# One test for narrow targets ahead of the first sweep, a node product table in seven steps, and a final update bank by bank

## The chip, the cores and the metric

The kernel runs on one core of a Trainium2 chip. The metric is the device time of one execution in microseconds. Five engines work side by side, each with its own instruction stream: TensorE (PE, with its weight loads as PEld), VectorE (DVE), ScalarE (ACT), GpSimd (POOL) and SyncE (SP), which only issues DMAs here. They meet at semaphores. TensorE writes PSUM, which has eight banks of 512 float32 columns.

## The reference, cut to what matters

The reference is a four-layer graph network on 3125 nodes with 16 features and 103125 edges, sorted by target. Each layer gathers by edge, sums by node, adds to the node features and normalises.

```python
x = _layernorm(x + _L0_gnn_ref(...))   # mean of edge features by target node
x = _layernorm(x + _L1_gnn_ref(...))   # two relational layers, 8 relations: 16 -> 32 -> 16
x = _layernorm(x + _L2_gnn_ref(...))   # hyperbolic messages, 230 relations
x = _layernorm(x + _L3_gnn_ref(...))   # below

# layer 3
m = einsum('ei,ej,ijh->eh', x[col], edge_attr, W_msg_tp) * c1
m = silu(m) @ W_msg_lin * c2
agg = segment_sum(m, row)
u = einsum('ni,nh,ihk->nk', x, agg, W_upd_tp) * c3
u = silu(u) @ W_upd_lin * c2
out = x + u
```

## The kernel before, in words

Nodes are 25 windows of 128; edges are 806 tiles of 128, in 62 groups of 13 tiles. The work is four sweeps over the groups, with node work between them: `l0` sums edge features (layer 0), `l1a` and `l1b` are the two halves of layer 1, `l2` is layer 2. Then comes `last_layer`, the sweep of layer 3, and the final update. Each sweep is written as two peeled groups, a loop of 30 or 29 passes with two groups each, and at times two tail groups (`pairs`).

Targets are sorted, so a tile mostly touches two neighbouring blocks of nodes. The setup works out whether all tiles are that narrow and leaves the flag in `narrow`, read into a register on DVE and on PE. Each sweep has a near form and a wide one. The near form of `l0` lies in `near_first` (DVE, L1018 to L1187) and `near_group` (PE), the wide one in `wide_first` and `wide_group`; `messages` on DVE and `scatter` on PE choose for `l1a` and `l1b`. So DVE and PE each pass four tests `If(narrow)`: for `l0`, `l1a` and `l1b`, each with its near code, its wide code right behind it and common code after both; and one ahead of `l2`, behind which all that is left of the network (`rest_of_network`) stands twice. The near path jumps over the wide code at the end of each. What comes right behind each jump: after `l0`, PE's closing product (L1691), for which DVE's copy L1394 waits; after `l1a`, DVE's tick L1428, for which PE's transposes L1850 wait; after `l1b`, DVE's L1444 and then the means L1427, for which PE's L1886 waits. After `l2` the near code simply runs on into the tick L1513.

In `l2` ScalarE asks for the square-root table ahead of time (`ask_root`, L784): one activation into `warm`, which waits on a semaphore for the one before.

Ahead of layer 3 the table of node products is made. PE transposes the 25 windows of `xc` into PSUM (L1922, 3200 columns on 16 partitions), DVE copies all of it to `nodeT` (L1549), and PE multiplies 49 overlapping windows of nodes by `wz_sb`, 16 rows by 128 columns (L1930), in two rounds of 28 and 21, both into the PSUM columns from 0 on. Each round is split in three bf16 parts of full width: ACT copies the high part (L812), DVE subtracts it into `z_rest` (L1553), ACT copies the middle part (L814), DVE subtracts again for the low part (L1556). Round two on PE waits until DVE's L1553 has read round one. When both are done, PE clears a bank, ACT builds the first one-hots (L836) and the sweep begins.

The final update goes through four sets of 100 rows. For each, DVE ticks PE (L1636), PE makes 4 banks of products (L2005, 2048 columns), DVE waits for all four, multiplies by the sums (L1637) and adds up by 16 (L1641), and ticks again. PE and DVE take turns. Then ACT applies silu (L741), PE transposes (L2010) and multiplies (L2014), and DVE normalises and gives the output away (L1644 to L1661).

On DVE `link` gives each instruction a semaphore and waits for it at once, so chained steps don't overlap.

## Time and profile before

| | |
|---|---|
| median of 3 runs | 2951.82 us (2951.32 to 2952.32) |
| profiled execution, its own time | 2952.11 us |
| its span, first to last instruction | 2950.3 us |
| mean granted TensorE clock | 0.947 |
| busy: PE, DVE, ACT, POOL | 2534.6, 2269.5, 1832.7, 1531.3 us |
| share of the span: PE, DVE, ACT, POOL | 86%, 77%, 62%, 52% |
| the chain that ended last | DVE 35%, PE 26%, issue 17%, POOL 8%, DMA 7%, DVEq 4% |

The time is 1.8 us longer than the span. Times are from the span's start. The granted clock is a share of full speed: 1.0 is 2.4 GHz and 0.5 is 1.2 GHz. "issue" is time in which an engine waited for nothing that the profile shows. A row of the timeline gives start, length, engine, line, operation, out<-in with shapes, count, and in brackets the idle time ahead of it and what ended that.

### The profile page before, as it was taken

The numbers are of one execution on the slowest core, as the hardware profiler recorded it, in microseconds if no ns is written. First come the engines' busy times: TensorE is split into PE (matmuls) and PEld (weight loads), VectorE is DVE, ScalarE is ACT, GpSimd is POOL, SyncE is SP. The second block draws the span as 40 slices with busy tenths as digits, with TensorE's granted clock in tenths as the row PEclk, the third lists the DMA queues.
The fourth block names the chain that finished last, engine by engine and source line by source line (L and its number), as shares of the span: only waits on it lengthen the run. The fifth ranks groups of instructions, "written<-read, shape, count | busy, mean of one in ns | idle before, by whom it ended". The sixth has DMA issues, their size and how long they took to land.

```text
span 2950.3 us, 79296 instructions
## 1 busy us (share of the span) xinstructions
PE 2534.6 (86%) x26124; PEld 2146.8 (73%) x26125; DVE 2269.5 (77%) x5453; ACT 1832.7 (62%) x3966; POOL 1531.3 (52%) x1710
## 2 busy tenths in 40 slices
PE   0759999997899999997567889998885799999995
PEld 0649999995688888886227889888884566666662
DVE  8876666664777777773658898998994899999994
ACT  0026777772355555550246888888882799999990
POOL 0017777771666666660006777777771244444440
PEclk9979999998899999998898999999996899999998
DMA  4013211111211111110592111111212122222220
GB/s 164 0 26 81 52 36 36 38 34 40 48 48 45 46 37 33 31 31 13 224 412 50 34 36 37 37 37 37 35 31 89 64 93 92 92 93 93 92 75 4
DMA packets 126910, 191.45 MB, mean 65 GB/s; under 512 B 44660, under 2 KB 103500, under 8 KB 123128
## 3 DMA queue, kind: packets, MB, share of 16 engines
q1 hardware_dynamic: 85176, 176.32, 18.0%
q0 software_dynamic: 41664, 14.30, 4.4%
q8 instruction: 31, 0.51, 0.1%
q14 instruction: 39, 0.32, 0.0%
HBM read 141.04 MB, written 49.47 MB: 65 GB/s over the span
## 4 chain that ended last, share of the span: by engine, by line
DVE 35%; PE 26%; issue 17%; POOL 8%; DMA 7%; DVEq 4%; ACT 2%; ACTq 0%; SPq 0%; POOLq 0%
PE acc L1707 14%; POOL rows L689 8%; DVE edge_keys L1578 7%; PE acc L1687 7%; DVE big L1599 4%; DMA rows<-x_table,gather_row 4%; DVE rows L1136 3%; DMA t_table<-big 3%; DVE big L1617 2%; DVE big L1148 2%; DVE big L1101 1%; DVE moving L1187 1%; PE acc L1889 1%; PE acc L1865 1%; DVE big L1057 1%
## 5 line engine op out<-in xcount | busy, mean ns | idle before, releaser
L1707 PE MATMUL acc<-big 128*128 128x144 bf16 (+1 forms) x10044 | 890.1, 251 | 119.8 <-DVE big L1061 83.9
L1707 PEld LDWEIGHTS acc<-big 128*128 128x128 bf16 x10044 | 776.4, 101 | 213.1 <-issue 89.3
L751 ACT ACTIVATE node_work<-count,edge_keys 128x128 bf16<-128x128 f32 x2418 | 725.7, 387 | 35.4 <-PE acc L1687 15.6
L689 POOL DMA_INDIRECT rows<-t_table,gather_row x496 | 499.2, 1006 | 191.8 <-issue 134.3
L1687 PE MATMUL acc<-select,hot_lane 128*128 128x32 f32 (+2 forms) x4836 | 570.9, 277 | 23.3 <-DVE select L1270 22.9
L1687 PEld LDWEIGHTS acc<-select,hot_lane 128*128 128x128 f32 x4836 | 560.1, 193 | 30.2 <-issue 28.4
L757 ACT ACTIVATE hot_lane<-node_work 128x1664 f32<-128x1664 bf16 x186 | 296.0, 1592 | 423.4 <-PE acc L1687 421.2
L689 POOL DMA_INDIRECT rows<-h_table,src_node x434 | 411.6, 948 | 246.6 <-issue 115.0
L689 POOL DMA_INDIRECT rows<-x_table,gather_row x372 | 359.3, 966 | 270.6 <-DMA x_table<-xc 156.9
L1687 PE MATMUL acc<-big,edge_keys 128*128 128x400 bf16 x2418 | 430.6, 333 | 21.7 <-DVE edge_keys L1578 21.6
L1101 DVE TENSOR_TENSOR big<-acc,hot_window 128x432 f32<-128x432 f32 (+2 forms) x496 | 295.0, 603 | 170.0 <-PE acc L1707 159.2
L1687 PEld LDWEIGHTS acc<-big,edge_keys 128*128 128x128 bf16 x2418 | 230.2, 98 | 187.4 <-issue 33.0
L720 POOL TENSOR_TENSOR edge_keys<-msg,edge_keys 128x112 f32<-128x112 f32 x124 | 146.0, 1178 | 391.6 <-ACT edge_keys L823 391.6
L1721 PE MATMUL acc<-big 128*128 128x136 bf16 x3720 | 245.2, 230 | 0.0
L1721 PEld LDWEIGHTS acc<-big 128*128 128x128 bf16 x3720 | 240.5, 103 | 0.0
L836 ACT ACTIVATE node_space<-count_c,src_blk 128x400 bf16<-128x400 bf16 x434 | 231.8, 615 | 3.0 <-DVE moving L1556 3.0
L1121 DVE TENSOR_REDUCE rows<-big 128x48 f32<-128x432 f32 (+1 forms) x372 | 219.3, 617 | 0.0
L1057 DVE TENSOR_SCALAR big<-big,part_c 128x896 bf16<-128x896 bf16 (+2 forms) x558 | 212.4, 417 | 6.2 <-DMA big<-rel_rows 6.2
L1578 DVE TENSOR_TENSOR edge_keys<-edge_keys 128x896 bf16<-128x896 bf16 x372 | 213.4, 627 | 0.0
L1018 DVE TENSOR_TENSOR hot_small<-count,edge_keys 128x26 f32<-128x26 f32 x248 | 45.9, 185 | 171.7 <-DMA rows<-x_table,gather_row 143.9
L844 ACT ACTIVATE big<-node_space 128x2800 bf16<-128x2800 bf16 x62 | 157.1, 2533 | 0.0
L1950 PE MATMUL acc<-moving,select 128*128 x1612 | 149.4, 220 | 0.0
(340 smaller groups left out, 3094.5 us busy)
## 6 DMA issues: line engine op xcount, KB each, us to landing
t_table<-big SPq DMA_DIRECT2D x25, 1840.0 KB, 6.5
hot_lane<-near_rows SPq DMA_DIRECT2D x62, 416.0 KB, 3.4
hot_lane<-window_rows SPq DMA_DIRECT2D x62, 416.0 KB, 3.5
big<-lane_rows SPq DMA_DIRECT2D x62, 224.0 KB, 3.2
big<-lane_rows SPq DMA_DIRECT2D x62, 192.0 KB, 3.1
big<-lane_rows SPq DMA_DIRECT2D x62, 160.0 KB
big<-rel_rows SPq DMA_DIRECT2D x62, 160.0 KB
rows<-t_table,gather_row POOLq DMA_INDIRECT x496
```

The lines of the kernel that those rows point to most:

```text
L689: nc.gpsimd.indirect_dma_start(out=rows[:, s, k, 0:dim], out_offset=None, in_=table, in_offset=bass.IndirectOffsetOnAxis(ap=row[:, t:t + 1 ...
L751: last = nc.scalar.activation(lane_far[:, k * P:(k + 1) * P], count[:, 0:P], ACT.Abs, scale=-1.0, bias=dst_key[:, bass.ds(g * G + k, 1)])
L757: nc.scalar.activation(hot_lane[:, s, :, :].rearrange("p k e -> p (k e)"), lane_far, ACT.Relu, bias=1.0, scale=-1.0).then_inc(s_lanehot[ph ...
L836: last = nc.scalar.activation(away[:, k * BLK8:(k + 1) * BLK8], count_c[:, :], ACT.Abs, scale=-1.0, bias=src_blk8[:, bass.ds(g * G + k, 1)])
L844: nc.scalar.activation(hot_even[s][:, :], away[:, :], ACT.Relu, bias=1.0, scale=-2.0).then_inc(s_hoteven, 1)
L1057: return V.tensor_scalar(hot_T[ph][s][c], lane_row[ph][s], part_c[:, c:c + 1], None, ALU.is_equal)
L1101: V.tensor_tensor(picked(ph, s, j), gathered(ph, s, j).rearrange("p t (d w) -> p t d w", w=WPC), hot_window[:, s, k0:k1, :][:, :, None, :] ...
L1121: V.reduce_sum(to, picked(ph, s, j), AX_X).then_inc(s_row[ph], 1)
L1578: last = V.tensor_tensor(spread[h][i][:, 0:n * P].rearrange(by, l=LO8, d=D), hot_low[h][:, 0:n * P].rearrange(by, l=LO8, d=D), part_l3[h][ ...
L1687: return M.matmul(to, lanes, mv, start=False, stop=False, skip_group_check=True)
L1707: last = M.matmul(to[:, k - k0, :], hot_T[ph][s][c][:, k * P:(k + 1) * P], x_part[ph][i][:, c * XW[ph]:(c + 1) * XW[ph]], start=(c == 0 an ...
L1721: last = M.matmul(to[:, k - k0, :], hot_R[s][c][:, k * P:(k + 1) * P], w_sel[i][:, at0:at0 + WX], start=(c == 0 and i == 0), stop=(c == RC ...
```

## The change

**One test.** DVE and PE test `narrow` once, ahead of `l0`. Behind it the whole network stands twice: once near, once wide. The instructions of the near path are otherwise those of before.

**`ask_root`.** Each of the 62 activations writes a column of `warm` of its own; the semaphore and its wait are gone.

**Product table.** Seven steps: six of 8 windows and one of 1, in three slots of two PSUM banks. PE tells DVE after 12 transposed windows; DVE copies these, and ACT the other 13 when all are there. PE starts step 0 after DVE's copy, waits for ACT's ahead of step 1, and ahead of step r (from 3 on) for DVE's first subtraction of step r-3. ACT does the high part of step r and then the middle part of step r-1; DVE the first subtraction of r and then the second of r-1.

**Final update.** PE makes 16 banks one after the other and waits, for bank q, only until DVE has multiplied bank q-4. DVE multiplies bank q (100x512) and then adds up bank q-1 (100x512), with a semaphore for each kind and no wait right behind an instruction. PE's single operand tick is given once.

```diff
-                if not_first(n):
-                    act.wait_ge(s_warm, n)
-                nc.scalar.activation(warm[:, :], part[:, 0:1], ACT.Sqrt).then_inc(s_warm, 1)
+                nc.scalar.activation(warm[:, bass.ds(n, 1)], part[:, 0:1], ACT.Sqrt)
...
-            for r, (u0, u1) in enumerate(((0, ZROUND), (ZROUND, ZWIN))):
-                act.wait_ge(s_zps, r + 1)
-                nc.scalar.copy(z_part[0][:, u0 * P:u1 * P], acc[:, 0:(u1 - u0) * P]).then_inc(s_zhigh, 1)
+            act.wait_ge(s_posed_t, 1)
+            nc.scalar.copy(nodeT_flat[:, NW_A * P:], acc[0:D, NW_A * P:NW * P]).then_inc(s_nodeT_a, 1)
+            def z_mid(r):
+                u0, u1 = ZSTEPS[r]
                 act.wait_ge(s_zrest, r + 1)
                 nc.scalar.copy(z_part[1][:, u0 * P:u1 * P], z_rest[:, u0 * P:u1 * P]).then_inc(s_zmid, 1)
-            act.wait_ge(s_zlow, 2)
+            for r, (u0, u1) in enumerate(ZSTEPS):
+                act.wait_ge(s_zps, r + 1)
+                nc.scalar.copy(z_part[0][:, u0 * P:u1 * P], z_ps(r, u1 - u0)).then_inc(s_zhigh, 1)
+                if r:
+                    z_mid(r - 1)
+            z_mid(ZOUT - 1)
+            act.wait_ge(s_zlow, ZOUT)
...
+                V.memset(tick[:, :], 0.0).then_inc(s_topose, 1)
+                for q in range(4 * NBT):
+                    bt, c = q // 4, q % 4
+                    dve.wait_ge(s_yps, q + 1)
+                    if q >= 4:
+                        dve.wait_ge(s_vb, q - 3)
+                    V.tensor_tensor(y_prod[:, c * BANK:(c + 1) * BANK]...,
+                                    y_ps[:, c * BANK:(c + 1) * BANK]...,
+                                    agg_b[:, bt * LD + c * 2 * D:bt * LD + (c + 1) * 2 * D]..., ALU.mult
+                                    ).then_inc(s_yprod, 1)
+                    if q:
+                        v_sum(q - 1)
...
-            with dve.If(narrow):
-                rest_of_network(True)
+            with dve.If(narrow):
+                network(True)
...
+                for r, (u0, u1) in enumerate(ZSTEPS):
+                    if r == 1:
+                        pe.wait_ge(s_nodeT_a, 1)
+                    if r >= ZSLOTS:
+                        pe.wait_ge(s_zrest, r - ZSLOTS + 1)
...
+                for q in range(4 * NBT):
+                    bt, c = q // 4, q % 4
+                    if q >= 4:
+                        pe.wait_ge(s_yprod, q - 3)
+                    M.matmul(y_ps[:, c * BANK:(c + 1) * BANK], x_bT[:, bt * PB:(bt + 1) * PB],
+                             upd_sb[:, c * BANK:(c + 1) * BANK], start=True, stop=True).then_inc(s_yps, 1)
```

## Rows read from the trace of the kernel before

**Rows 1.** Page, part 4: the chain that ended last, shares by engine.
```profile
DVE 35%; PE 26%; issue 17%; POOL 8%; DMA 7%; DVEq 4%; ACT 2%; ACTq 0%; SPq 0%; POOLq 0%
```
**Rows 2.** Timeline at the ends of the l0, l1a and l1b sweeps, DVE and PE.
```profile
183.93 0.49 PE L1691 MATMUL acc<-zeros 128*128 128x128 f32 x2 [2.86 <-issue]
...
693.92 0.06 DVE L1428 MEMSET tick<- 128x1 f32 x1 [5.76 <-issue]
...
1355.32 1.00 DVE L1444 SCALAR_TENSOR_TENSOR gather_row<-src_row,edge_keys 128x806 int32<-128x806 f32 x1 [3.29 <-issue]
```
**Rows 3.** Chain in order of time, between L1160 and L1513 at the end of l2.
```profile
2239.52 0.06 issue
```
**Rows 4.** DMA view, 687 to 694 us, then 2238 to 2240 us: packets, MB, share; load, KB, us.
```profile
q14 instruction: 2, 0.02, 0.6%
...
big<-in_wstack SPq DMA_DIRECT2D x1, 1848.0 KB, 7.7
...
DMA packets 0, 0.00 MB, mean 0 GB/s; under 512 B 0, under 2 KB 0, under 8 KB 0
```
**Rows 5.** Timeline, DVE, start of the l2 sweep (as in l1a and l1b).
```profile
1558.11 5.61 DVE L1279 MEMSET moving<- 128x6656 f32 x1 [1.33 <-issue]
```
**Rows 6.** Waits over the span: engine line, releaser, us in total, times, longest.
```profile
ACT sq_e L790 <- DVE rows L1136: 79.4, 61, 14.9
```
**Rows 7.** Timeline of the product table, PE, DVE and ACT.
```profile
2264.96 4.24 PE L1922 MATMUL acc<-ident,xc 128*16 128x128 f32 x25 [17.19 <-DVE tick L1548]
2269.25 3.48 DVE L1549 COPY node_space<-acc 16x3200 f32<-16x3200 f32 x1 [4.34 <-PE acc L1922]
...
2272.78 10.69 PE L1930 MATMUL acc<-wz_sb,node_space 16*128 16x128 f32 x56 [3.57 <-DVE node_space L1549]
...
2283.50 3.15 ACT L812 CAST weights_big<-acc 128x3584 bf16<-128x3584 f32 x1 [19.80 <-PE acc L1930]
2286.75 3.89 DVE L1553 TENSOR_TENSOR big<-acc,weights_big 128x3584 f32<-128x3584 f32 x1 [14.03 <-ACT weights_big L812]
...
2290.70 9.32 PE L1930 MATMUL acc<-wz_sb,node_space 16*128 16x128 f32 x42 [7.23 <-DVE big L1553]
...
2300.05 2.40 ACT L812 CAST weights_big<-acc 128x2688 bf16<-128x2688 f32 x1 [6.20 <-PE acc L1930]
2302.49 2.96 DVE L1553 TENSOR_TENSOR big<-acc,weights_big 128x2688 f32<-128x2688 f32 x1 [4.71 <-ACT weights_big L812]
...
2310.93 3.74 ACT L836 ACTIVATE node_space<-count_c,src_blk 128x400 bf16<-128x400 bf16 x7 [3.02 <-DVE moving L1556]
```
**Rows 8.** Windows: us, PE busy (records), granted clock, DMA share, GB/s.
```profile
76.00:181.00 105.00, 79.64 (x1613) 1.00 0.00 0
...
2268.00:2274.00 6.00, 2.43 (x23) 1.00 0.43 138
2275.00:2283.00 8.00, 8.00 (x39) 0.50 0.59 215
...
2937.00:2941.00 4.00, 2.85 (x12) 0.50 0.02 4
```
**Rows 9.** Chain in order of time, final update, first and last of four rounds.
```profile
2897.70 3.69 PE acc L2005 x8
...
2926.49 5.39 PE acc L2005 x8
...
2931.90 2.30 DVE big L1637
...
2934.22 2.30 DVE big L1641
...
2936.67 0.64 ACT big L741
```
**Rows 10.** Timeline, DVE in l2: instructions with no wait right behind them.
```profile
2171.15 1.07 DVE L1148 TENSOR_TENSOR big<-acc,h_row 128x408 f32<-128x408 f32 x2 [0.51 <-issue]
...
2172.14 0.57 DVE L1136 TENSOR_REDUCE rows<-big 128x24 f32<-128x408 f32 x1
```

More of the change, by code:

```diff
@@ L115 @@
 ZWIN = 49
-ZROUND = 28
+ZSTEP = 8
+ZSTEPS = [(u, min(u + ZSTEP, ZWIN)) for u in range(0, ZWIN, ZSTEP)]
+ZSLOTS = 3
+ZOUT = len(ZSTEPS)
+NW_A = 12
 WIN64 = 64
@@ L231, in build, with z_ps @@
         acc_src = acc[:, 0:BLK8]
+        def z_ps(r, n):
+            return acc[:, (r % ZSLOTS) * 2 * BANK:(r % ZSLOTS) * 2 * BANK + n * P]
         y_ps = acc[0:PB, 3 * BANK:7 * BANK]
@@ L1407, in _ @@
-            link(V.tensor_tensor(s_["f"][:, :], s_["g"][:, :], deg[:, :], ALU.mult))
-            link(V.tensor_scalar(s_["f"][:, :], s_["f"][:, :], EPS, None, ALU.add))
-            link(V.reciprocal(s_["f"][:, :], s_["f"][:, :]))
-            link(V.tensor_tensor(w_node[:, :], s_["g"][:, :], s_["f"][:, :], ALU.mult))
-            layer_norm(nb[:, :, :])
-            V.memset(tick[:, :], 0.0).then_inc(s_table, 1)
-            split_features("l1a", xc)
-            link(V.tensor_scalar(inv_rel[:, :, :], counts, 1.0, None, ALU.max))
@@ L1416, in _ @@
-            V.reciprocal(inv_rel[:, :, :], inv_rel[:, :, :]).then_inc(s_inv, 1)
-            dve.wait_ge(s_inv, 1)
-            V.memset(tick[:, :], 0.0).then_inc(s_sumread, 1)
-            messages("l1a")
-            by_half = [slice(j * NB_HALF, (j + 1) * NB_HALF) for j in range(2)]
-            def mean_of(j, d):
-                to = totals_b[:, by_half[j], 0:d]
-                give(V.tensor_tensor(to, to, inv_key[:, by_half[j]][:, :, None].to_broadcast([P, NB_HALF, d]), ALU.mult))
-            to_tensor(V.memset(tick[:, :], 0.0))
@@ L1441, in _ @@
-            dve.wait_ge(s_hin, 16)
-            split_features("l1b", h_in)
-            messages("l1b")
-            V.scalar_tensor_tensor(gather_row[:, :], src_row[:, :], float(R2), rel230_f[:, :], ALU.mult, ALU.add
-                                   ).then_inc(s_index, 1)
-            mean_of(0, H1)
-            mean_of(1, H1)
-            split_relations()
-            for j in range(2):
-                taken()
-                V.tensor_copy(x_blk[:, j, :], acc[0:NB_HALF, j * BANK:j * BANK + BN * D]).then_inc(s_y, 1)
@@ L1723, in relation_rows, with scatter_first @@
                     last.then_inc(s_allr, 1)
-            def scatter_first():
-                first = [pe.alloc_register(f"first_column_l0_{k}") for k in range(RUNS0)]
+            def scatter_first(near_path):
+                first = [pe.alloc_register(f"first_column_l0_{k}_{int(near_path)}") for k in range(RUNS0)]
                 def near_group(g, s, i):
@@ L1810, in sweep @@
                     pairs(pe, group, tail=2)
-                if near_path is not None:
-                    sweep(near_group if near_path else all_blocks_group)
-                    return
-                with pe.If(narrow):
-                    sweep(near_group)
-                with pe.Else():
-                    sweep(all_blocks_group)
+                sweep(near_group if near_path else all_blocks_group)
             def to_nodes(to, of):
@@ L1834, in transposes @@
                 last.then_inc(s_posed, 1)
-            scatter_first()
-            operand_ready()
-            for to, c0, c1 in ((misc[:, 0:NW * D], 0, D), (counts_ps, D, F0)):
-                for b in range(BW0):
-                    last = M.matmul(to, select0[:, SHIFT0 - BN0 * b:SHIFT0 - BN0 * b + P],
-                                    sums_0[:, b:NB0:BW0, c0:c1], start=(b == 0), stop=(b == BW0 - 1))
-            last.then_inc(s_posed, 1)
-            pe.wait_ge(s_sumread, 1)
-            pe.wait_ge(s_xpart, 1)
@@ L1845, in _ @@
-            scatter("l1a")
-            pe.wait_ge(s_weights, 7 * 16)
-            operand_ready()
-            pe.wait_ge(s_invld, 16)
-            for j in range(2):
-                M.transpose(misc[:, j * NB_HALF:(j + 1) * NB_HALF], inv_T[:, j, :], ident[0:NB_HALF, 0:NB_HALF])
-            pe.wait_ge(s_xblk, 16)
-            for c in range(4):
-                at0 = 6 * BANK + c * NB_HALF
-                last = M.transpose(acc[:, at0:at0 + NB_HALF], x_blk[:, c // 2, (c % 2) * P:(c % 2 + 1) * P],
-                                   ident[0:NB_HALF, 0:NB_HALF])
```

400 lines of the change are left out of this document (226 added, 174 removed).

## The prediction, made from the kernel before alone

> **What bounds the kernel now.** I read the chain that ended last first [rows 1]. No engine has more than 35% of it, and 17% is "issue": the kernel hands over from one engine to the next, so what counts is which hand-over each edit shortens, not who is busy. The edits lie in three places, so I read three timelines: the ends of the first three sweeps [rows 2], the product table [rows 7] and the final update [rows 9]. The reader is to see that in each of them one engine works while all others stand, so time taken out there comes off the span one for one, unless another engine becomes late. The sweeps themselves, with most of the span, keep their instructions.
>
> **Part one: one test instead of four.** Removed are two tests ahead of `l1a` and `l1b`, one ahead of `l2`, and the three jumps over wide code. The jumps are what costs. Behind `l0`, PE stands 2.86 us with nothing to wait for ahead of L1691. Behind `l1a`, DVE stands 5.76 us ahead of its tick L1428, for which PE's L1850 waits. Behind `l1b`, DVE stands 3.29 us ahead of L1444 [rows 2]. The control is the end of `l2`, where the near code runs on with no jump: the same step from L1160 to the next tick has 0.06 us of issue [rows 3]. While the first long stall lasts, packets of instructions move; at the end of `l2` none do [rows 4]. So each stall is the fetch of code that lies past the wide branch. The one behind `l1a` is longest, and it alone lies beside a large load (the relation weights, issued at that moment), which I take as its reason.
>
> The Trainium skill ("Runtime: NRT & Kernel Launch", Instruction fetch mechanics) says that prefetch is sequential and that a taken branch out of the two blocks held waits for a DMA; the trace agrees, with 2.86 to 5.76 us a stall.
>
> With an ordinary gap of 0.06 to 0.11 us left in each place, the parts are 2.75 + 5.69 + 3.2 = 11.6 us. All three are on the path. After `l0`, DVE's L1394, the normalisation, the node table and the first gathers follow L1691 in a row. After `l1b`, the means and PE's products follow L1444. After `l1a`, what is late next is the load of the relation weights, 7.7 us long and issued as the sweep ends, near 688 [rows 4]: it lands near 695.7. Between the tick, now near 688.2, and the splitting of the weights DVE has a copy and two multiplications and waits for PE's transposes, so it may reach the splitting up to 2 us early and wait. PE's products of layer 1, which run beside the splitting, cover that, and I cost it at nothing; without the cover it is those 2 us.
>
> Bounds. From below: a straight run of code may still wait somewhere for its next block. The nearest rows are the three stalls; if the least of them, 2.86 us, came back twice, 11.6 would be 5.9. From above: ahead of the large memset at the start of `l1a`, `l1b` and `l2`, DVE stands 1.33 us each time [rows 5], each time a few instructions behind a test. It is the same to 0.01 us in all three places, although the code between differs, so I put it down to the memset and keep it. If it is the test's, 4.0 us more go. Range of this part 6 to 15.6, value 11.6: the stalls are measured, and the control is clean.
>
> **Part two: `ask_root`.** 62 semaphore waits go that were long met. ScalarE stands 79.4 us over 61 groups ahead of its next step, waiting for DVE [rows 6], 1.3 us each, so this cover hides the saving. Value 0; if the cover were gone, a wait that is met costs at most the 0.06 us of rows 3, and 62 of them 3.7 us. I keep 0 as the low end too, as nothing is added.
>
> **Part three: the product table.** Before, it runs from the first transpose at 2264.96 to 2310.93, when ACT's L836 is released [rows 7]. Nothing overlaps except round two on PE. Rates from the rows: ACT takes 3.15 us for 3584 columns and 2.40 for 2688, which is 0.837 ns a column and 0.15 us fixed, so 1.01 us for 1024. DVE's 3.89 and 2.96 give 1.04 ns and 0.17, so 1.23 us for 1024 and 0.30 for 128.
>
> *Start.* The first 12 transposes are done near 2264.96 + 4.24 x 12/25 = 2267.0, and DVE's copy of 1536 columns takes 1.75 us (3.48 x 1536/3200, and the fixed part), so it ends near 2268.9, inside the transposes, which end at 2269.2. PE starts step 0 at 2269.3 instead of 2272.78. ACT's copy of 1664 columns takes 1.54 us and ends at 2270.8; step 0 hides it.
>
> *PE's level.* A product of 16 rows takes 9.32/21 = 0.444 us at the lower level (0.5, 1.2 GHz) and so 0.222 at the full one. Before, the level was full from the transposes until about 2274 and then fell although PE was wholly busy: it stays at 0.5 for all of 2275 to 2283 [rows 8]. In round two PE was busy for 9.32 us at 0.444 each without a rise. I infer that these thin products don't hold the level. In the new order PE goes straight from the transposes to the products, and I let the level fall at 2273.5, between the earliest I can think of (2272) and the old time (2274.8).
>
> *Steps.* PE finishes step 0 at 2271.0, step 1 at 2272.8, step 2 at 2275.7 (the fall lies in it), then 8 x 0.444 = 3.55 us a step: 2279.3, 2282.8, 2286.4, and the last, single product at 2286.8. ACT needs 2 x 1.01 and DVE 2 x 1.23 = 2.46 us a step, so both keep up and PE is the bound. New waits: PE's for slot r-3 is long met, since DVE's first subtraction is less than one step behind. DVE's second subtraction of r-1 stands behind its first of r, which waits for ACT's high part of r, so the tail is longer than a lone step: after step 5 come ACT's high part (1.01), DVE's subtraction (1.23) or ACT's middle part of step 4 and high part of step 6 (1.0 + 0.26), the middle part of 5 (1.01), DVE's subtraction of 5 (1.23) and of 6 (0.30), and gaps: 5.3 us. The end is 2291.8, and 2310.93 - 2291.8 = 19.1 us go.
>
> Bounds. All products at the lower level: PE done at 2291.1, end near 2296, 15 us. All at the full level: DVE's 12 subtractions bound it, from ACT's first copy on: 2272.1 + 12 x 1.23 + 0.6, end near 2287.5, 23.4 us. Value 19.
>
> **Part four: the final update.** Before, from PE's start at 2897.70 to DVE's end at 2936.52 [rows 9]: 38.8 us, in which PE and DVE alternate. DVE alone needs 4 x (2.30 + 2.30) = 18.4 us of it. PE's first four products take 3.69 us, the later ones 5.39, as each starts at the lower level after DVE's turn.
>
> The 100x512 halves cost DVE more in fixed parts but overlap. Two 128x408 multiplications with no wait right behind them take 1.07 us together, where a single instruction of 408 columns takes 0.57, and the L1136 behind starts at 2172.14, before they end [rows 10]: the second adds 0.50 us, which is 408 x 1.044 ns and 0.074 us. For 512 columns that is 0.61 us, and a bank of two instructions 1.22. Sixteen are 19.5 us. Ahead of them is PE's first bank (3.69 less three banks of 0.855: 1.12 us), behind them 0.1 us of drain: 20.7 in all, so 18.1 us go.
>
> The Trainium skill ("VectorE: DVE Perf Modes", The DRAIN you can't avoid) speaks against this: the next DVE instruction can't issue until the pipe is empty, waits or none. By it a bank would cost 2 x 0.72 us and the part would bring 14.6. The trace disagrees, with 1.07 us for two [rows 10], and I go by the row; the page itself allows an earlier start in some cases.
>
> PE at the full level needs 0.855 us a bank, 70% of DVE's 1.22, so DVE is the bound if the level holds. It held at 1.0 through all of `l0`, where PE was busy 76% of the time [rows 8]. If it were 0.5 throughout, PE's 16 x 1.71 = 27.4 us and the last bank's 1.7 would set the end: 9.7 us go. If DVE did not overlap, 16 x 1.44 and 1.2: 14.6. Value 18.1. PE's last pieces L2010 and L2014 were busy for 2.85 us at 0.5 [rows 8]. They now come right behind a busy PE, and at the full level they would take 1.4 less. As I don't see where the level falls, I take 0.5.
>
> **Sum.** 11.6 + 0 + 19.1 + 18.1 + 0.5 = 49.3 us. The profiled execution took 2952.11 with a span of 2950.3; its successor would take 2902.8. The median of the runs is 0.3 lower, 2951.82, and gives 2902.5.
>
> **The rivals.**
> *A. The fetches come back.* A loop end or a block's edge in the longer straight code costs what the jumps cost. For it: more code lies ahead of each engine. Against: the end of `l2` [rows 3], which is just such a run. Part one falls to 0: 2914.1. Chance 0.09.
> *B. The final update is bound by PE at the lower level, or by a DVE that does not overlap.* For it: PE fell to 0.5 in each turn before. Against: PE had stood for DVE's whole turn, 4.6 us, each time, and it held in `l0`. Part four brings 9.7 to 14.6 us: 2906 to 2911. Chance 0.13.
> *C. More goes than I sum.* The memset gaps go with the tests (4.0), or the table's products keep the full level (4.3): 2894 to 2898. Chance 0.13.
> *D. Slower than before: a loop that needs three blocks of code.* The loops of DVE and PE now lie elsewhere. If a loop's two groups reached over one block more than the engine holds, each pass would fetch again. At the least stall, 2.86 us, a loop of 30 passes costs 86 us, and the time would be about 2988; the change loses from the 18th such fetch on. Against: no loop does it now, and packets of instructions are few, none in the window at the end of `l2` [rows 4]; the loop bodies keep their length. Chance 0.02.
>
> **How the numbers follow.** My forecast, all three parts as summed, has 0.63. Its own range comes from the level's fall in the table (2 us either way), DVE's pitch (1 us) and PE's level after `l1a` (2 us): 2898 to 2907. For 8 in 10 the range takes in most of B and C and the weaker forms of A: 2893 to 2912. What can be told from no change is about 0.2%, 6 us, and everything but D lies more than 35 us below: faster 0.97, same 0.01, slower 0.02.
>
> **What would show it.** Right: L1691, L1428 and L1444 with idle times under 0.3 us and "issue" down by 11 us; the table's steps on PE 3.5 us apart, ACT and DVE beside them, the sweep of layer 3 starting 46 - 19 = 27 us after the first transpose; the 16 banks at 1.22 us on DVE, with PE at 1.0. Wrong: a stall over 1 us where the jumps were or shortly behind; a step time of 2.4 us in the table (full level) or an end over 31 us after the first transpose; a bank at 1.44 or 1.71 us; and sweeps of another length, which I take as fixed.

## The result and the profile after

| | before | after |
|---|---|---|
| median | 2952.07 us (2951.32 to 2953.23, 4 runs) | 2905.98 us (2903.34 to 2907.72, 4 runs) |
| ratio | | 0.9846 (0.9832 to 0.9860) |
| profiled execution, its span | 2952.11, 2950.3 us | 2907.72, 2905.9 us |
| mean granted clock | 0.947 | 0.951 |

The change takes 46 us off. The forecast was 2902.5 us with a range of 2893 to 2912, so the measured time lies inside, 3.5 us above the point. The profiled execution is the slowest of its four.

From the page of the kernel after, the busy times, the instruction queues and the chain that ended last:

```profile
PE 2532.9 (87%) x26124; PEld 2146.6 (74%) x26125; DVE 2267.2 (78%) x5484; ACT 1835.5 (63%) x3977; POOL 1569.0 (54%) x1710
...
q8 instruction: 25, 0.41, 0.1%
q14 instruction: 32, 0.26, 0.0%
...
DVE 34%; PE 26%; issue 17%; POOL 8%; DMA 8%; DVEq 4%; ACT 2%; ACTq 0%; SPq 0%; POOLq 0%
```

The shares of the chain are those of [rows 1] to a per cent: 46 us are 1.6% of the span, and shares can't show such a change. The busy times of PE and DVE differ by 2 us. What went was time in which one engine stood. To find it, the span is cut at twelve events that both kernels have, each read from the timeline:

| stretch | before | after | difference |
|---|---|---|---|
| start to DVE's copy behind `l0` | 184.46 | 182.86 | -1.60 |
| to the clearing at `l1a` | 27.50 | 27.36 | -0.14 |
| `l1a`, clearing to the weights' load | 475.81 | 478.28 | +2.47 |
| to DVE's tick | 6.15 | 0.82 | -5.33 |
| layer 1 between its sweeps | 55.49 | 55.80 | +0.31 |
| `l1b` | 602.10 | 601.98 | -0.12 |
| to DVE's next step | 3.81 | 0.56 | -3.25 |
| to the end of `l2`, with the tangent table | 883.78 | 882.19 | -1.59 |
| to the node store | 25.71 | 26.37 | +0.66 |
| product table, store to layer 3's start | 46.12 | 28.48 | -17.64 |
| layer 3's sweep | 583.16 | 583.27 | +0.11 |
| final update, sweep's end to silu | 42.58 | 24.31 | -18.27 |
| rest | 13.63 | 13.62 | -0.01 |

The three places where the jumps stood, from the timeline of the kernel after (start, length, engine, line, operation, and the idle time ahead in brackets, left out where it is none):

```profile
182.33 0.49 PE L1723 MATMUL acc<-zeros 128*128 128x128 f32 x2
...
689.32 0.06 DVE L1442 MEMSET tick<- 128x1 f32 x1
...
1347.66 1.00 DVE L1458 SCALAR_TENSOR_TENSOR gather_row<-src_row,edge_keys 128x806 int32<-128x806 f32 x1
```

These are L1691, L1428 and L1444 of [rows 2], with 2.86, 5.76 and 3.29 us ahead of them. None has an idle time now. The packets of the two instruction queues fell from 31 and 39 to 25 and 32. [Rows 4] show such packets beside the stall behind `l1a` alone; the other two stalls had them too. The DMA view of the kernel before over the stalls behind `l0` (181.07 to 183.93 us) and `l1b` (1352.03 to 1355.32), and of the kernel after over the like places (179 to 183 and 1346 to 1349), where no instruction queue appears:

```profile
q8 instruction: 1, 0.02, 2.9%
q14 instruction: 1, 0.01, 1.0%
...
q8 instruction: 1, 0.02, 1.8%
q14 instruction: 1, 0.01, 0.6%
```

```profile
DMA packets 0, 0.00 MB, mean 0 GB/s; under 512 B 0, under 2 KB 0, under 8 KB 0
...
q1 hardware_dynamic: 102, 0.21, 27.5%
```

So the fetch of code, which the prediction argued from one stall, stands beside all three, and goes with them.

The product table after the change:

```profile
2256.37 4.57 PE L1948 MATMUL acc<-ident,xc 128*16 128x128 f32 x25 [17.19 <-DVE tick L1561]
2259.14 1.75 DVE L1562 COPY node_space<-acc 16x1536 f32<-16x1536 f32 x1 [2.82 <-PE acc L1948]
2260.93 19.18 PE L1959 MATMUL acc<-wz_sb,node_space 16*128 16x128 f32 x98
2260.98 1.54 ACT L822 COPY node_space<-acc 16x1664 f32<-16x1664 f32 x1 [5.87 <-PE acc L1948]
...
2272.90 1.01 ACT L830 CAST weights_big<-acc 128x1024 bf16<-128x1024 f32 x1 [1.46 <-PE acc L1959]
2273.95 1.23 DVE L1572 TENSOR_TENSOR big<-acc,weights_big 128x1024 f32<-128x1024 f32 x1 [1.06 <-ACT weights_big L830]
2275.09 1.21 DVE L1568 TENSOR_TENSOR moving<-big,moving 128x1024 bf16<-128x1024 f32 x1
2276.32 1.01 ACT L830 CAST weights_big<-acc 128x1024 bf16<-128x1024 f32 x1 [1.46 <-PE acc L1959]
...
2284.70 0.63 ACT L855 ACTIVATE node_space<-count_c,src_blk 128x400 bf16<-128x400 bf16 x1 [1.04 <-DVE moving L1568]
```

The copy (1.75 us) and ACT's and DVE's parts (1.01 and 1.23) have the lengths of the forecast. ACT's high parts stand 3.42 us apart, each waiting for PE: PE is the bound, as forecast. And the final update:

```profile
2873.58 0.69 DVE L1665 TENSOR_TENSOR big<-acc,big 100x512 f32<-100x512 f32 x1 [0.17 <-PE acc L2036]
2874.19 0.68 DVE L1657 TENSOR_REDUCE big<-big 100x32 f32<-100x512 f32 x1
2874.78 0.68 DVE L1665 TENSOR_TENSOR big<-acc,big 100x512 f32<-100x512 f32 x1
2875.38 0.68 DVE L1657 TENSOR_REDUCE big<-big 100x32 f32<-100x512 f32 x1
```

Two instructions in 1.19 us, each beginning 0.08 us ahead of the end of the one before. PE was at the full level all this time (stretch, its length, PE's busy time and instructions, granted clock):

```profile
2872.00:2887.00 15.00, 14.56 (x32) 1.00 0.00 0
```

### The profile page after: what moved, and what is told of

It is laid out like the page before. It is cut to its first block, busy times and chain, and to the rows that moved or that the text cites. A ratio compares the mean times of both kernels' runs of the same rounds, so it can differ in the third digit from the quotient of the medians.

```text
span 2905.9 us, 79398 instructions
## 1 busy us (share of the span) xinstructions
PE 2532.9 (87%) x26124; PEld 2146.6 (74%) x26125; DVE 2267.2 (78%) x5484; ACT 1835.5 (63%) x3977; POOL 1569.0 (54%) x1710
## 4 chain that ended last, share of the span: by engine, by line
DVE 34%; PE 26%; issue 17%; POOL 8%; DMA 8%; DVEq 4%; ACT 2%; ACTq 0%; SPq 0%; POOLq 0%
PE acc L1739 14%; POOL rows L702 8%; DVE edge_keys L1597 7%; PE acc L1719 7%; DMA rows<-x_table,gather_row 4%; DVE big L1618 4%; DVE rows L1155 3%; DMA t_table<-big 3%; DVE big L1636 2%; DVE big L1167 2%; DVE big L1120 1%; DVE moving L1206 1%; PE acc L1916 1%; PE acc L1892 1%; DVE big L1076 1%
## 5 line engine op out<-in xcount | busy, mean ns | idle before, releaser
L702 POOL DMA_INDIRECT rows<-h_table,src_node x434 | 448.5, 1033 | 210.1 <-issue 122.0
L1719 PE MATMUL acc<-big,edge_keys 128*128 128x400 bf16 x2418 | 432.3, 334 | 20.7 <-DVE edge_keys L1597 20.6
L1037 DVE TENSOR_TENSOR hot_small<-count,edge_keys 128x26 f32<-128x26 f32 x248 | 46.1, 186 | 176.3 <-DMA rows<-x_table,gather_row 146.8
```

Source lines behind the costliest of these rows:

```text
L702: nc.gpsimd.indirect_dma_start(out=rows[:, s, k, 0:dim], out_offset=None, in_=table, in_offset=bass.IndirectOffsetOnAxis(ap=row[:, t:t + 1 ...
L1719: return M.matmul(to, lanes, mv, start=False, stop=False, skip_group_check=True)
```

## Experiments: the parts alone

Four kernels, taken beside ten runs of the kernel before with a median of 2951.62 us.

**tests_only**: the single test is made in the kernel before; table, final update and `ask_root` stay old. DVE's part of the diff, cut:

```diff
-            messages("l0")
...
-            messages("l1a")
...
-            messages("l1b")
...
+            with dve.If(narrow):
+                network(True)
```

> The kernel before with the single test alone (table, final update and root request as before). Theory: the stalls behind the three jumps were fetches and go for good, 2.75 + 5.7 + 3.2 us; in the changed kernel the sweep of l1a was 2.5 us longer and l2's 1.35 us shorter, which I put down to chance from run to run. So this kernel is 9 to 12 us faster than before (about 2941.5), with l1a between 475 and 479 us. Rival: the new placement of the code itself makes the l1a sweep longer; then l1a is again about 2.5 us longer than before in this kernel, and the gain is 6 to 9 us. Rival 2, fetches come back elsewhere: gain under 5 us and a stall over 1 us of issue somewhere behind a sweep.

Measured: 2943.24 us (2940.90 to 2944.21), ratio 0.9970 (0.9957 to 0.9982): 8.4 us less, not 11.6. The stretches: 5.33 us and 3.25 us went behind `l1a` and `l1b`, 1.5 in the stretch up to `l0`'s end, and `l1a` itself was 477.81 us long, 2.0 more than before. That is the outcome of the first rival (6 to 9 us less with a longer `l1a`), not of the theory (9 to 12). The old table took 48.11 us here, 2.0 more than before, but layer 3's sweep behind it 580.97 in place of 583.16: the two together are 629.1 to 629.4 us in all four kernels with the old table.

**table_only**: the new product table in the kernel before.

> The kernel before with the product table in seven steps alone. Theory: PE's thin products at the lower level bound it, and the table took 17.6 us less from its first transpose to the first one-hots of the sweep in the changed kernel; here the same 17 to 19.5 us, so about 2934. If the four tests or the other parts had a share in it, the difference would be off this by over 2 us.

Measured: 2930.95 us (2928.92 to 2932.63), ratio 0.9931 (0.9917 to 0.9945): 20.7 us less. The table's stretch was 25.87 us, 20.3 shorter, which is more than the 17 to 19.5 expected; wide_rows below shows why. With layer 3's sweep behind it, the gain is 21.8 us.

**final_only**: the new final update in the kernel before.

> The kernel before with the final update bank by bank alone. Theory: DVE sets the pace, 1.22 us a bank, 18.1 to 18.4 us less: about 2933.8. Rival, by the rule that DVE's pipe empties between any two instructions: 1.44 us a bank, 14.6 us less: 2937.4. Rival, PE at the lower level: 9.7 us less: 2942.

Measured: 2932.99 us (2931.93 to 2933.46), ratio 0.9937 (0.9923 to 0.9950): 18.6 us less. The stretch was 24.32 us, as in the kernel after.

**after_again**: the kernel after itself, for the sum.

> The changed kernel itself, once more, beside its three parts. If the parts add up and nothing else changed, its gain is the sum of the three, within 2 us. If the length of the l1a sweep is chance, it will differ from the 478 us of the first profile; if it comes from the code's placement, it is 478 us again.

Measured: 2905.34 us (2902.85 to 2907.49), ratio 0.9841 (0.9828 to 0.9855): 46.3 us less. The parts alone give 8.4 + 20.7 + 18.6 = 47.7. `l1a` took 478.36 us, as expected if the code's placement made it longer; that this doesn't settle it is shown below. So the parts add up, and the new `ask_root`, which is in none of the three, is worth nothing that can be measured: the sweep `l2` took 679.28 us in tests_only with the old one and 679.64 and 679.43 in the two profiles with the new one. Over seven profiles in which the code of `l2` is that of the kernel after, it took 678.6 to 681.9 us, so an effect under 1 us would not show.

## Experiments: the bank pitch, and PE's level in the table

**no_overlap**: the adding up of bank q behind its own multiplication.

```diff
-                    if q:
-                        v_sum(q - 1)
-                v_sum(4 * NBT - 1)
+                    v_sum(q)
```

> The kernel after, with the adding up of bank q put right behind its multiplication, and so with a wait between the two, in place of the adding up of bank q-1. My theory: two instructions of DVE with no wait between them overlap, and a bank costs 1.22 us by that; with the wait it costs 1.42 to 1.45, and the final update, from layer 3's end to silu, grows from 24.3 to about 27.7 us. Rival (by the Trainium skill, VectorE: DVE Perf Modes, The DRAIN you can't avoid): an instruction waits for the one ahead in any case; then the change costs nothing, 24.3 us, or only the semaphore's way, some 0.05 us a bank, 25 us.

Measured: the final update's stretch grew from 24.31 to 27.09 us; the whole is 2906.69 us (2902.53 to 2907.24), where 2.8 us don't stand out from the spread (and the table took 25.92 us in this profile, 2.6 less than in the kernel after). Of the 2.8 us, 0.9 lie ahead of the first multiplication, where PE's first bank met the lower level (0.50 from 2868 to 2871.2); the banks account for the other 1.9. The timeline:

```profile
2871.75 0.69 DVE L1665 TENSOR_TENSOR big<-acc,big 100x512 f32<-100x512 f32 x1
2872.47 0.69 DVE L1657 TENSOR_REDUCE big<-big 100x32 f32<-100x512 f32 x1
2873.08 0.68 DVE L1665 TENSOR_TENSOR big<-acc,big 100x512 f32<-100x512 f32 x1
```

The dependent adding up starts 0.72 us behind the multiplication, the free multiplication 0.61 us behind the adding up: 1.33 a bank (1.32 on the mean). The 1.42 to 1.45 that I expected counted two dependent steps where there is one; 0.72 + 0.61 is what the overlap theory gives. The rival (24.3 to 25 us) falls. By the rule of the Trainium skill ("VectorE: DVE Perf Modes", The DRAIN you can't avoid), as the prediction told it, the next instruction waits for the pipe to empty in any case, and a bank would take an estimated 1.44 us with or without the wait. The trace disagrees: 1.19 without and 1.33 with it.

**full_rows**: one bf16 product of 128 rows ahead of each thin product, into a bank not in use.

```diff
+                        M.matmul(misc[:, 0:P], ident_bf16[:, 0:P], ident_bf16[:, 0:P], start=True, stop=True)
```

(`ident_bf16` stands for `ident` read as bf16.)

> The kernel after, with one bf16 product of full size (128 rows, 128 columns) into a spare PSUM bank ahead of each of the 49 products of 16 rows. My theory: it is the thin products that don't hold PE's level. Then with full rows between them the granted clock stays at 1.0 through the table, a step on PE takes 8 x (0.222 + 0.06) = 2.3 us, DVE with 2 x 1.23 = 2.46 us a step becomes the bound, and the stretch from the node store to the start of layer 3 falls from 28.5 us to 24 to 25. Rival: the level falls whatever the products are (say because of the idle time that lies before the transposes); then the added products cost 49 x 0.11 = 5.4 us at the lower level, the step takes 4.4 us and the stretch is 33 to 34 us long.

Measured: 2929.45 us (2923.40 to 2929.84), and a stretch of 51.73 us, which no theory gave. The timeline shows why it told nothing:

```profile
2258.42 0.23 PE L1959 MATMUL acc<-ident 128*128 128x128 bf16 x1
2258.58 0.48 PE L1961 MATMUL acc<-wz_sb,node_space 16*128 16x128 f32 x2
2258.99 0.23 PE L1959 MATMUL acc<-ident 128*128 128x128 bf16 x1
```

A pair took 0.57 us at the full level where the thin product alone takes 0.22. The rest is more than I had allowed for the short bf16 product (0.06), and I put it down to the changes between bf16 and float32; the added loads of weights were not separated from them. The level fell here too, 6.8 us after it rose, with PE busy all the time by the profile. As PE may have waited inside each pair, this run doesn't tell what full rows alone would do.

**wide_rows**: the 49 products made from other operands of 128 rows, float32 like the old ones. It leaves out the product table: layer 3 works on wrong values, with the same work.

```diff
-                                        nodeT_flat[:, u * WIN64:u * WIN64 + P], wz_sb[:, :], start=True, stop=True)
+                                        ident[:, :], lin_sb[:, :], start=True, stop=True)
```

> The kernel after, with the 49 products of the table made from other operands of full height: the identity times the weights of the last step, 128 rows in place of 16, the same 128 float32 columns, the same PSUM places and waits. The product table is left out by that: what layer 3 reads is wrong in value, its work is the same. In the run with bf16 products in between, PE was not tested with full rows alone, since each change between bf16 and float32 cost it near 0.3 us. Theory: 16 rows don't hold PE's level, 128 do. Then the clock stays at 1.0 through the table, a step takes PE 1.8 us, DVE with 2.46 us a step is the bound, and the stretch from the node store to the start of layer 3 is 24 to 25 us in place of 28.4. Rival: the level falls 7 to 9 us behind the first transpose whatever the rows are; then the step stays at 3.41 us and the stretch at 26 to 28.5.

Measured: one run, 2898.91 us, with a stretch of 22.63 us. The products, and PE in two stretches of six microseconds:

```profile
2257.80 11.22 PE L1959 MATMUL acc<-lin_sb,ident 128*128 128x128 f32 x98 [0.20 <-DVE node_space L1562]
...
2257.00:2263.00 6.00, 5.80 (x52) 1.00 0.80 265
2263.00:2269.00 6.00, 6.00 (x54) 1.00 0.61 232
```

In the kernel after, the same count of columns took 19.18 us. Its level in two stretches, with those of table_only below:

```profile
2260.00:2263.00 3.00, 3.00 (x27) 1.00 0.57 164
2264.00:2284.00 20.00, 16.12 (x76) 0.50 0.29 105
```

```profile
2266.00:2272.00 6.00, 5.74 (x52) 1.00 0.47 159
2273.00:2287.00 14.00, 11.07 (x52) 0.50 0.31 119
```

Sixteen rows don't hold the level, with PE wholly busy; 128 rows do, with a product every 0.223 us. With PE out of the way DVE is the bound, and its steps stand 2.27 us apart in the trace. The second pair of fences shows where the table's two lengths come from. In the kernel after, PE reached the full level 3.6 us behind the node store and lost it 3.4 us later; in table_only it reached it 3.1 us behind and kept it for 6.8 us. A thin product takes 0.223 us at the full level and 0.427 at the lower, so one stretch is 28.48 and the other 25.87 us. Other profiles show the one or the other value and nothing between: after, after_again, column_first and clear_early 28.3 to 28.5, table_only, no_overlap and column_later 25.7 to 25.9.

The traces say more on which of the two an execution gets. Where the level rose 2.7 to 3.1 us behind the first transpose, it lasted 6.8 us (before, column_before, table_only, no_overlap, column_later, and full_rows with its mixed products). Where it rose 3.5 to 5.8 us behind, it lasted 3.4 us (after, after_again, column_first, clear_early, tests_only, final_only). In wide_rows it rose 3.0 us behind, so its like is table_only: 22.63 us stand against 25.87, and there the level lasted 17.1 us, past the last product. No profile shows 128 rows after a late rise, and what moves the rise was not tried.

## Experiments: the 3 us of l1a

In the six profiles taken first, `l1a` took 477.8 to 478.4 us with the single test (tests_only, after, after_again) and 474.3 to 475.8 with four (before, table_only, final_only). GpSimd is the bound there: six gathers a group, 0.944 us each with 0.30 us between them. The group of its gathers over this sweep (count, busy time, mean ns) before and after:

```profile
L689 POOL DMA_INDIRECT rows<-x_table,gather_row x372 | 359.3, 966 | 270.6 <-DMA x_table<-xc 156.9 <-issue 97.2 <-DMA rows<-x_table,gather_row 15.5
```

```profile
L702 POOL DMA_INDIRECT rows<-x_table,gather_row x372 | 361.2, 971 | 269.2 <-DMA x_table<-xc 155.2 <-issue 97.8 <-DMA rows<-x_table,gather_row 14.9
```

So 1.9 of the 2.5 us lie in the gathers themselves. Most take 0.94 us. Of the 372, 42 took over 1.0 us before and 53 after, and all but one or two of these lie beside DVE's bf16 one-hots. One such place of the kernel after, and the like of the kernel before, where the two start together:

```profile
423.73 1.17 DVE L1076 TENSOR_SCALAR big<-big,part_c 128x896 bf16<-128x896 bf16 x3
...
423.84 1.18 POOL L702 DMA_INDIRECT rows<-x_table,gather_row  x1 [0.30 <-issue]
```

```profile
424.50 1.17 DVE L1057 TENSOR_SCALAR big<-big,part_c 128x896 bf16<-128x896 bf16 x3
424.51 0.94 POOL L689 DMA_INDIRECT rows<-x_table,gather_row  x1 [0.30 <-issue]
```

Over the sweep, gathers of the kernel after that start 0.1 or 0.2 us behind the one-hots (some 40 of them) take 1.09 to 1.13 us on the mean. The Trainium skill ("SBUF — State Buffer", SBUF: two separate sides) says that DVE in some of its faster modes and GpSimd share a pair of ports as an exclusive lock, so that a GpSimd DMA waits for DVE. The rows agree in kind, with 0.15 to 0.19 us a gather on the mean.

**column_first**: DVE's small float32 one-hot ahead of the bf16 ones in `l1a` and `l1b`, so that these start 0.2 us later. (They are three instructions a group; the expectation below calls them seven.) Part of the diff:

```diff
+                if ph != "l2":
+                    own_column(ph, g, s)
                 for c in range(CHUNKS):
                     last = src_chunk(ph, s, c)
```

> The kernel after; in l1a and l1b DVE makes the small window one-hot (float32, 0.21 us) ahead of the seven bf16 one-hots instead of behind them, so that these start 0.2 us later against GpSimd's gathers. My theory for the 3 us that l1a gained in length: GpSimd's gather takes 1.0 to 1.2 us in place of 0.944 when it starts 0.1 to 0.3 us behind the start of DVE's bf16 one-hots, and the one test shifted the two against each other by 0.1 us. Then far fewer gathers of l1a are longer than 1.0 us (53 in the kernel after), their excess falls from 10.4 us to under 4, and l1a takes 470 to 473 us in place of 478.3; the whole about 2899 to 2902. Rival: the long gathers are not DVE's doing, or the gathers and the one-hots find back into the same phase since both follow the landing of the data; then the sweep stays at 478 and the whole at 2905.

Measured: 2900.83 us (2899.59 to 2901.50), 5 us below the kernel after and outside its spread. `l1a` 475.54, `l1b` 599.41 us, and 32 long gathers in place of 53. The whole came out as the theory has it, `l1a` did not: 470 to 473 us were expected. And the shorter `l1b` is not the order's doing: full_rows and wide_rows took 599.3 us for it without the reordering, full_height 602.1 with it.

**column_later**: as that, and one more float32 instruction of 64 columns (0.1 us) between the two.

```diff
+                    V.tensor_tensor(count2[:, :], count[:, 0:64], count[:, 0:64], ALU.mult)
```

> The kernel after with the small window one-hot first, and one more float32 instruction of 64 columns behind it in l1a and l1b, so that the bf16 one-hots start another 0.1 to 0.15 us later. With the first shift the gathers that start 0.1 us or more behind the one-hots were 38 of 69 and took 1.0 to 1.13 us, while those that start with them or ahead took 0.944. Theory: with the second shift fewer than 20 are left behind them, the excess in l1a falls from 6.9 us to 3 to 5, and l1a takes 472.5 to 474.5 us against 475.5, the whole about 2899 (l1b, where the added instruction costs 0.1 us a group at most, may give some back). Rival: the phase follows the one-hots, or the first shift's gain was chance: l1a at 475.5 to 478 and the whole at 2901 to 2906.

Measured: 2901.33 us (2900.80 to 2903.66), `l1a` 475.99 us, 48 long gathers. The gathers that start 0.1 to 0.4 us behind the one-hots went from 33 to 5, but 21 others (1 in column_first) now start 1.1 us behind, meet the last of them and take 1.08 us. The busy time of the gathers stays: 358.6 us against 358.7. The theory foresaw a further gain and is wrong in that: one collision is traded for another.

**column_before**: the reordering of column_first in the kernel before.

> The kernel before (four tests), with the one reordering of the run that made the small window one-hot first in l1a and l1b, and nothing else. That run came out 5 us below the kernel after, with l1a 2.5 and l1b 2.7 us shorter. If the gain came from undoing a shift that the one test brings, the kernel before has little to gain in l1a: its long gathers are 42 with 7.5 us of excess, and I expect l1a at 473 to 475.5 and the whole at 2949 to 2952. Rival: the reordering is simply better in any kernel, with l1a 2.5 us shorter than its 474.3 to 475.8 and the whole near 2946.5.

Measured: 2953.21 us (2951.11 to 2956.91) against 2951.66, ratio 1.0005 (0.9995 to 1.0014); `l1a` 477.17 us with 49 long gathers. So the order is no gain in this kernel, and the rival falls. But a kernel with four tests can have the long `l1a` too, which I had not expected.

What follows. That gathers beside the bf16 one-hots are slower is shown, and that `l1a` is longer where more of them are. Over the fourteen profiles it took 474.3 to 474.4 us with 35 to 39 long ones, 475.2 to 476.0 with 32 to 48, 477.2 to 478.5 with 49 to 59. Why the single test leads to more of them is open. Why the reordering gives 5 us in the kernel after, in two kernels of four runs each, and none in the kernel before is open too. The code up to the table is the same in the kernel after, after_again, no_overlap, full_rows and wide_rows, and in their profiles `l1a` took 478.28, 478.36, 477.64, 475.71 and 478.52 us; `l1b` took 601.98, 602.15, 602.24, 599.29 and 599.31. So one kernel has short and long sweeps in different executions, mostly the long `l1a` here, and `l1b` jumps by 2.7 us. This, and the two lengths of the table, is as large as the 4 to 5 us by which executions of one kernel differ, and one profile can't assign 3 us to an edit.

## Experiments: what else was there

**clear_early**: the sums of `l2` cleared ahead of its first one-hots.

```diff
+                if ph == "l2":
+                    V.memset(sums_flat, 0.0).then_inc(s_evac[ph], 1)
                 lanes_hot(ph, 0, 0, 0)
-                V.memset(sums_flat, 0.0).then_inc(s_evac[ph], 1)
+                if ph != "l2":
+                    V.memset(sums_flat, 0.0).then_inc(s_evac[ph], 1)
```

> The kernel after, with DVE's clearing of the sums for l2 (6656 columns, 5.61 us, and 1.33 us ahead of it) moved ahead of the first one-hots, into the 7.2 us in which DVE waits for their data. Theory: the clearing is then hidden, and the sweep's first own rows start when PE has gathered them, near 4 us earlier; l2 ends 4 to 5 us earlier, the whole near 2901. On the 1.33 us: if they belong to the clearing itself they stand ahead of it here too; if they come from GpSimd's gathers beside it (none runs at the new place for the first 3.9 us) they are gone. Rival: the first groups are set by the gathers and the clearing was hidden anyway; then nothing changes, 2905.

Measured: 2904.63 us (2902.88 to 2905.08), about 1 us less. The clearing and the first own rows:

```profile
1540.91 5.61 DVE L1298 MEMSET moving<- 128x6656 f32 x1 [1.34 <-issue]
...
1552.07 0.61 DVE L1120 TENSOR_TENSOR big<-acc,hot_window 128x432 f32<-128x432 f32 x1 [3.54 <-PE acc L1742]
```

Counted from the tick ahead of the sweep, the first own rows come 3.4 us earlier, but the first group's squares only 2.2 and the last group's 1.1: the gathers set the first groups. The 1.3 us ahead of the clearing came along to a place where no gather runs. They stay at 1.33 and 1.34 us in all three places of the kernel after too, where the tests are gone. So they belong to the clearing (or to the code right ahead of it), as the prediction took it, and not to the tests.

**full_height**: a version that computes all of it. The table's products read 128 rows, 112 of them against weights that GpSimd sets to zero at the start; with column_first and clear_early. GpSimd also clears the 128 rows of `node_space` once, in the setup. Part of the diff:

```diff
-        wz_sb = sb("wz_sb", [D, P])
+        wz_sb = sb("wz_sb", [P, P])
...
+            nc.gpsimd.memset(wz_sb[:, :], 0.0).then_inc(s_wzero, 1)
...
+            nc.gpsimd.memset(node_rows, 0.0).then_inc(s_wzero, 1)
...
-                                        nodeT_flat[:, u * WIN64:u * WIN64 + P], wz_sb[:, :], start=True, stop=True)
+                                        node_rows[:, u * WIN64:u * WIN64 + P], wz_sb[:, :], start=True, stop=True)
```

> A version that should beat both kernels, and that computes all of it. The kernel after, with three edits: the table's products get full height (the node features in PSUM's transposed form stay on 16 partitions, but the product reads all 128, with the other 112 rows of the weights set to zero by GpSimd at the very start, when it is idle); the small window one-hot first in l1a and l1b; the sums of l2 cleared ahead of its first one-hots. Expected from the single runs: the table's stretch 22.6 us in place of 28.4 (26 in some executions), 2.4 to 5.8 less; 5 less by the second; 1 less by the third: 2893 to 2897 against 2905.5. Rival: zeros keep PE no busier than 16 rows do, so that the level falls as before; then the stretch stays at 26 to 28.5 and the whole at 2899 to 2900.

Measured: 2895.75 us (2892.10 to 2898.92, 5 runs) beside 2952.24, ratio 0.9806 (0.9793 to 0.9819), some 10 us below the kernel after. The stretch is 22.64 us:

```profile
2258.29 11.22 PE L1972 MATMUL acc<-wz_sb,node_space 128*128 128x128 f32 x98 [0.39 <-DVE node_space L1575]
...
2258.00:2269.00 11.00, 10.71 (x95) 1.00 0.75 271
```

Rows that meet zeros hold the level as well (it rose 2.7 us behind the first transpose, early as in wide_rows).

The time lies in the range expected, but not by the sum expected. In the profile `l1b` gained nothing (602.14 us) and the second clearing costs time. GpSimd's clearing of `node_space` and DVE's instruction beside it, and the same instruction in the kernel after:

```profile
49.76 2.83 POOL L714 MEMSET node_space<- 128x3200 f32 x1
50.29 2.73 DVE L993 TENSOR_SCALAR moving<-moving,flag 128x806 f32<-128x806 f32 x1
```

```profile
50.22 0.64 DVE L986 TENSOR_SCALAR moving<-moving,flag 128x806 f32<-128x806 f32 x1
```

DVE is the chain there, and PE's first product comes at 72.47 us, where the other thirteen profiles have it at 70.1 to 70.8. So 2 us of the table's gain are given back, and a clearing at another time might keep them; that was not tried.

## Why the prediction was right, point by point

**The jumps.** Right in place and mechanism: the three stalls are gone with the packets beside them, and nothing of them came back, so rival A falls. Rival D (a fetch in each pass of a loop) falls as well, since the sweeps keep their lengths to 0.2 us, but for 2.5 us of `l1a`, where it would cost 86. The two behind `l1a` and `l1b` brought 5.33 and 3.25 us, against 5.69 and 3.2 forecast. That the load beside it made the stall of `l1a` the longest was not tested.

The first brought 1.60 instead of 2.75 in this pair of profiles. The rest is PE's very first ten products: they took 7.02 us in the kernel after and 5.99 before, but 5.99 to 7.63 over the fourteen profiles, with four tests as with one. Counted from PE's first product and without these ten, the stretch is 108.4 to 108.6 us with four tests and 105.4 to 105.5 with one, so some 3 us went.

DVE did arrive early at the weights, as foreseen, and waited 0.80 us for the load [the load: rows 4]:

```profile
695.99 2.08 DVE L1392 CAST weights_big<-big 128x3696 bf16<-128x3696 f32 x1 [0.80 <-DMA big<-in_wstack]
```

The prediction costed that at nothing; the stretch between the sweeps is 0.31 us longer.

**Where the part fell short.** The step that failed is "sweeps of another length, which I take as fixed". `l1a` grew by 2.5 us in the profile, and the part brought 8.4 instead of 11.6 us when made alone. What made it longer is open. Nor did the "issue" of the chain fall by 11 us, which the prediction gave as a sign of being right: it is 17.0% before, 16.8% in tests_only and 17.4% after, which is 502, 494 and 505 us. In the whole kernel other waits are called by that name as well, so the sign was badly chosen; the stalls themselves show the effect.

**`ask_root`.** Right as far as can be seen: nothing beyond the 3 us by which `l2` differs between profiles.

**The product table.** Right in the bound and in the rates of ACT and DVE. Two sizes were off, both PE's. I let the level fall 8.5 us behind the first transpose; in the profile it fell after 6.9, in others after 7.0 to 9.9. Each microsecond of the full level that is lost costs some 0.9 us (an estimate from 0.223 and 0.427 us a product), so the earlier fall is worth the 1.5 us between 19.1 and 17.6. And a product at the lower level takes 0.427 us, not 0.444: 9.32/21 spreads the start and the end of the round over the products. That made the forecast 0.5 us too small, the other way. The 19.1 us lie between the 17.6 and the 20.3 measured, so that it came out close is in part luck: which length the profile would get was not foreseen. That thin products don't hold the level was an inference, and wide_rows shows it. The upper bound of 23.4 us (all at the full level) is what wide_rows got, 23.5.

**Rival C.** The memset gaps stay at 1.33 us with the tests gone, so the first half falls. The level was not kept through the table's thin products in any profile, so the second falls too.

**The final update.** Right to 0.2 us: 18.3 against 18.1. A bank costs 1.19 us, not 1.22, since both instructions overlap by 0.08. Rival B falls: PE stayed at 1.0, and DVE overlapped. The 0.5 us that the sum takes for PE's last pieces did not come: the rest behind silu is 13.62 us against 13.63. They ran at 0.50 again (2893 to 2896): PE had stood from 2887 on, and the level fell at 2891.

**The sum.** 49.3 us were forecast; the parts brought 47.7 one by one and 46.1 to 46.3 together. The two profiles differ by 44.4 us. Of the 4.9 missing there, 2.5 are `l1a`, 1.5 the table, 1.2 the first place and 0.5 PE's last pieces. The other stretches give some 0.8 us back, with 1.6 us less up to the end of `l2` among them, for which no cause was looked for.

## What to carry to other kernels

A jump over a long block of code can have a price that shows as "issue" behind it, 2.5 to 6.0 us each in the four profiles with the jumps. A straight run at a like place is the control, and the stalls could be summed as they stood. Where two engines take turns and each waits for the other's whole turn, cut the turn into banks and issue dependent steps one bank apart. Read the pitch of two free instructions from the trace rather than the length of one. Where short products of few rows bound a stretch of PE, try full height with zeros: it cost PE nothing at the full level and kept the clock at 2.4 GHz here. But look where the zeros are written, as the clearing held up DVE for 2 us. And before 3 us are put down to an edit in a kernel of 2900, look at how far the same code differs between executions.

## What the runs showed of the hardware

- With float32 products of 16 rows and 128 columns behind its transposes, PE lost the full clock level 3.4 or 6.8 us after it was granted, although it was wholly busy (0.223 us each before, 0.427 after). With 128 rows, 112 of them against zeros, it stayed at 1.0 for all 11.2 us, 0.223 us each; the level had risen early in this profile, as in wide_rows.
- A pair of one bf16 and one float32 product, in turns, took 0.57 us at the full level, where the float32 one alone takes 0.22. How much of it is the change of type was not separated.
- A GpSimd gather of 0.944 us takes 1.09 to 1.13 us if it starts 0.1 to 0.2 us behind bf16 comparisons on DVE, and near 0.95 us if it starts together with them.
- A DVE instruction on 128x806 float32 took 2.73 us beside GpSimd's clearing of 128x3200 float32 that had started 0.5 us earlier, and 0.64 us in each of the other thirteen profiles, without it. It ended 0.4 us behind the clearing.
- On DVE, an instruction of 100x512 float32 (0.68 us) is followed by a free one after 0.60 us and by one that waits for its result after 0.72.
- A clearing of 6656 columns on DVE has 1.33 us of idle time ahead of it at each of the four places where it stood. Its cause is open.
